# One 32 KB buffer for four users, the output stage's inputs fetched in the attention's last batch, and another order of PE's matmuls in an attention step

## The chip, the cores and the metric

The kernel runs on one core of a Trainium2 chip. The metric is the device time of one execution in microseconds (us): the median of several runs.

## The reference

A layer in float32 over x of 4 x 1024 x 256, with norms and residuals around three parts:

```python
# linear attention, 16 heads of 64
x = _layernorm(x + _L0_attn_ref(x, Wq, bq, Wk, bk, Wv, bv, Wo, bo))
# latent attention, 16 heads of 16, causal
scores = einsum('bqhd,bkhd->bhqk', qq, kk) * scale
probs = softmax(where(causal, scores, finfo.min))
y = einsum('bhqk,bkhd->bqhd', probs, v).reshape(B, S, H)
x = x + y @ W_o
# router and experts: one shared, 2 of 7 routed per token
xn = rmsnorm(x, w_ln2)
logits = xn @ W_router + routing_bias
x = x + shared(xn) + combined(xn, top_k(sigmoid(logits), 2))
x = _layernorm(x_in + x)
```

## The kernel before

The program has four blocks of code one behind the other, with a barrier of all engines between them: `linear_attention`, `latent_and_softmax`, `output_and_router` and `experts`. Inside a block each engine (SyncE for the transfers, POOL, ACT, DVE, PE) has its own list of instructions, written out by hand; the order in that list is the order of execution, and engines meet only through semaphores.

`latent_and_softmax` first makes queries and keys as three bf16 parts (`part`, stored to DRAM) and then runs the softmax attention. That goes over 4 batches and, in each, over 4 groups of 4 heads. A group is 12 steps (`Y_STEPS`, k = 0 to 11): for a block of 128 keys, the scores of 4 heads against up to 512 queries (line 1195, with a mask matmul on the diagonal, L1198), each into one of three PSUM banks in turn; ACT takes the exponential into `pt` (L1104); and PE multiplies the previous step's `pt` with the values (L1179, `weighted_sum`). The scores of head j wait until the exponential three before has freed the bank (`e_ready`).

The row maxima that the exponential needs are found one or two groups ahead by units (`unit`, L1138 with the mask L1141), 24 to a group and two to a step. A unit fills one of two double banks `psA`, and DVE reduces it (L1047). The unit two later waits for that (`max_used`). In step 8 PE turns the finished maxima of the next group (`transpose_maxima`, L1158), ACT copies them, and SyncE moves them into rows of `qs` (`store_maxima`, L959); PE waits for these rows at step 0 of the next group (`m_in`).

SyncE's list in the attention is, per group: load the inputs of a group three ahead (L946, L948), store the first half of y (L965), store the maxima, store the second half. Before the last batch it also clears the DRAM rows `x_slots` (L983, two transfers of 4864 KB each).

`output_and_router` goes over 8 blocks t of 512 tokens. SyncE loads y into the single buffer `yT` (L1484 for the first, `load_y` for the others), the rows of `x1` into `acc` (the tensor `sums`), the output weights, the router's weights, norm weights and bias (`wo`, `wr`, `ln2`, `rb`), and the raw weights of an expert per block (`load_w`, two buffers). POOL makes the identity (L1505 to L1510). PE transposes `yT` (L1653), DVE divides by the softmax sums (L1587, L1589), PE transposes again (L1643) and multiplies with `wo` (L1684), DVE adds `x1` (L1596), and so on to the norm and the router. DVE's list begins with the router's weights times `ln2` (L1581), behind a wait for all four of the small inputs:

```python
dve.wait_ge(w_in, 4 * DMA)
dve.wait_ge(const_ready, 5)
for c in range(DC):
    dve.tensor_scalar(wr2[:, c, :], wr[:, c, :], ln2[:, c:c + 1], None,
```

`experts` then runs 108 tiles of 128 rows through the experts, with rings of buffers for rows in and out.

Of the kernel before, what the change touches and what calls it, by code (L numbers as in the profile page):

```python
# [37 lines left out]
def linear_attention(nc, x, Wq, bq, Wk, bk, Wv, bv, Wo, bo, x1):  # L38
# [25 lines left out]
    with ExitStack() as ctx:  # L64
# [22 lines left out]
        qf = sb("qf", [P, PAIRS, S])  # L87
# [448 lines left out]
def latent_projections(nc, x1, w_ln1, W_kvd, W_qd, W_ku, W_qu, W_vu, W_ropeq, W_ropek, rope, qp, kp, v_dram, ctx, ring_ctx, spare):  # L536
# [29 lines left out]
    xT = sb("xnT", [P, DC, S])  # L566
# [4 lines left out]
    part = sb("part", [P, 4, 3, S], BF16)  # L571
# [293 lines left out]
def softmax_attention(nc, qp, kp, v_dram, y_dram, slots, ctx, pt, latent):  # L865
# [84 lines left out]
    def sync(sp):  # L950
# [168 lines left out]
    def tensor(pe):  # L1119
# [63 lines left out]
        def group(b, g, first, last):  # L1183
            for k, (qh, i) in enumerate(Y_STEPS):
# [7 lines left out]
                for j in range(GH):  # L1192
# [229 lines left out]
def output_and_router(nc, y_dram, x1, W_o, w_ln2, W_router, routing_bias,  # L1422
                      Wg_s, Wu_s, Wd_s, Wg_r, Wu_r, Wd_r, wgu_hi, wgu_lo, wd, xn_all, acc, logit, route):

    with ExitStack() as ctx:
# [688 lines left out]
```

## Time and profile before

| | us |
|---|---|
| median of 3 runs | 1713.02 |
| lowest and highest | 1711.16 and 1715.92 |
| the profiled execution, its own time | 1713.39 |
| its span, first to last instruction | 1711.7 |
| PE busy | 1491.7 (87%) |
| DVE busy | 1019.1 (60%) |
| ACT busy | 744.2 (43%) |
| POOL busy | 323.0 (19%) |

The attention's groups run from about 750 to 1265 us after the span's start, `output_and_router` from 1269 to 1398, `experts` from 1398 to the end. A row of the profile names the line, the engine and the operation, what is written and read, how many instructions it merges, and in square brackets how long the engine had been idle and what released it. PE is the matmul side of TensorE, PEld its weight loads, SPq the queue of SyncE. Matmuls are pipelined: the distance between two starts tells how long one occupies PE, its duration is longer.

### The profile page before, as it was taken

The page shows a single profiled execution, that of the slowest core. Times are in us where ns is not written, and L with a number is a line of the kernel's source. Part 1 is how long each engine was busy: PE and PEld are TensorE (multiplying, and loading weights), DVE is VectorE, ACT ScalarE, POOL GpSimd, SP SyncE. Part 2 cuts the span into 40 slices and gives each one's busy share as a digit, 9 for nine tenths or more (in the row PEclk, how much of TensorE's full clock was granted, in tenths as well). Part 3 has the DMA queues.
Part 4 walks back from the last instruction along what each step waited for, and adds up shares of the span by engine and source line. Part 5 has one row for each costly group of instructions (what it writes and reads, how often), then busy time and mean ns, then how long its engine had stood idle before and what let it go on. Part 6 is the DMA issues. An engine that isn't in the chain of part 4 may idle for free. (4 is left out here: it accounts for less than half of the span.)

```text
span 1711.7 us, 25951 instructions
## 1 busy us (share of the span) xinstructions
PE 1491.7 (87%) x8924; PEld 995.9 (58%) x8924; DVE 1019.1 (60%) x1829; ACT 744.2 (43%) x1771; POOL 323.0 (19%) x399
## 2 busy tenths in 40 slices
PE   6999999999998368489999999994968779999993
PEld 5677777777777234134444444441326667888882
DVE  6536436437523288666767767763505657558776
ACT  3512412412410244036676666763754333555543
POOL 3100100100100243100000000000005577405336
PEclk9999999999998689579999999996988879999997
DMA  4000100100100355652432433463025413535434
GB/s 138 25 25 1 49 25 0 49 25 0 50 1 0 108 199 227 151 167 65 95 92 69 107 76 81 101 231 84 14 85 187 166 59 130 169 104 168 138 95 133
DMA packets 101542, 157.95 MB, mean 92 GB/s; under 512 B 14348, under 2 KB 76172, under 8 KB 97852
## 3 DMA queue, kind: packets, MB, share of 16 engines
q1 hardware_dynamic: 95148, 139.75, 27.3%
q0 software_dynamic: 6144, 16.79, 3.1%
q8 instruction: 64, 1.05, 0.2%
q14 instruction: 42, 0.34, 0.1%
q10 hardware_dynamic: 144, 0.02, 0.0%
HBM read 89.97 MB, written 66.06 MB: 91 GB/s over the span
## 5 line engine op out<-in xcount | busy, mean ns | idle before, releaser
L1047 DVE TENSOR_REDUCE sm_mx<-sm_psMax 128x2 f32<-128x1024 f32 (+3 forms) x384 | 353.5, 954 | 173.8 <-PE sm_psMax L1141 90.1
L1104 ACT ACTIVATE pt<-sm_psS 128x512 f32<-128x512 f32 (+3 forms) x768 | 328.0, 494 | 187.2 <-PE sm_psS L1198 146.0
L1195 PE MATMUL sm_psS<-sm_qs,sm_ks 99*128 99x512 bf16 (+3 forms) x768 | 213.3, 333 | 33.6 <-DMA sm_qs<-sm_mt 30.2
L1138 PE MATMUL sm_psMax<-sm_ks,sm_qs 96*128 96x512 bf16 (+3 forms) x768 | 216.1, 345 | 25.8 <-DMA sm_vp<-v_rows 20.5
L1195 PEld LDWEIGHTS sm_psS<-sm_qs,sm_ks 99*128 99x128 bf16 x768 | 69.2, 98 | 202.5 <-ACT pt L1104 127.0
L1179 PE MATMUL sm_psO<-pt,sm_vp 128*32 128x512 f32 (+3 forms) x1536 | 163.7, 499 | 0.4 <-ACT sm_yb L1086 0.4
L1138 PEld LDWEIGHTS sm_psMax<-sm_ks,sm_qs 96*128 96x128 bf16 x768 | 73.1, 101 | 83.4 <-issue 26.5
L515 PE MATMUL psX<-kx,qf 128*128 128x256 f32 x512 | 116.4, 390 | 0.0
L463 PE MATMUL psX<-xs,kf 128*128 128x257 f32 x512 | 115.9, 380 | 0.0
L515 PEld LDWEIGHTS psX<-kx,qf 128*128 128x128 f32 x512 | 100.2, 196 | 15.1
L1141 PE MATMUL sm_psMax<-sm_mask,sm_ident 128*128 128x128 bf16 x512 | 107.6, 229 | 0.0
L1198 PE MATMUL sm_psS<-sm_mask_t,sm_ident 128*128 128x128 bf16 x512 | 104.9, 222 | 0.0
L463 PEld LDWEIGHTS psX<-xs,kf 128*128 128x128 f32 x512 | 96.5, 190 | 13.9
L1014 POOL TENSOR_TENSOR sm_neg<-sm_zero,sm_mx 128x32 f32<-128x32 f32 x16 | 4.3, 268 | 504.9 <-DVE sm_mx L1052 504.9
L1857 ACT ACTIVATE ex_silu<-ex_psG 128x256 f32<-128x256 f32 x108 | 41.4, 383 | 126.1 <-PE ex_psG L2022 126.1
L237 ACT ACTIVATE ke<-psQ,bq_c 128x512 f32<-128x512 f32 x64 | 44.1, 689 | 116.0 <-PE psQ L402 112.2
L220 ACT ACTIVATE ke<-ku,neg 128x512 f32<-128x512 f32 x64 | 45.9, 724 | 100.9 <-DVE ku L319 100.9
L1819 POOL DMA_INDIRECT ex_y_back<-y_slots,slot_of x64 | 62.0, 969 | 138.9 <-DMA y_slots<-ex_y_rows 120.7
L1901 DVE TENSOR_TENSOR ex_hidden<-ex_silu,ex_psG 128x256 f32<-128x256 f32 x108 | 44.5, 412 | 73.0 <-ACT ex_silu L1857 72.7
L2020 PE MATMUL ex_psG<-gate_up_hi,ex_xT_hi 128*128 (+1 forms) x216 | 86.7, 401 | 0.6 <-DVE ex_xT_lo L1894 0.5
L2022 PE MATMUL ex_psG<-gate_up_hi,ex_xT_lo 128*128 (+1 forms) x216 | 86.4, 400 | 0.0
L2021 PE MATMUL ex_psG<-gate_up_lo,ex_xT_hi 128*128 (+1 forms) x216 | 86.2, 399 | 0.0
(265 smaller groups left out, 2843.4 us busy)
## 6 DMA issues: line engine op xcount, KB each, us to landing
x_slots<-sm_clear SPq DMA_DIRECT2D x2, 4864.0 KB, 24.6
ex_xg<-x_slots SPq DMA_DIRECT2D x76, 128.0 KB, 2.1
y_slots<-ex_y_rows SPq DMA_DIRECT2D x76, 128.0 KB
v_rows<-lp_vs SPq DMA_DIRECT2D x4, 2048.0 KB, 11.2
sm_vp<-v_rows SPq DMA_DIRECT2D x16, 512.0 KB
y_cols<-sm_yb SPq DMA_DIRECT2D x32, 256.0 KB, 3.5
rt_yT<-y_cols SPq DMA_DIRECT2D x8, 1024.0 KB, 6.7
k_parts<-lp_part SPq DMA_DIRECT2D x24, 256.0 KB, 2.4
```

The lines of the kernel that those rows point to most:

```text
L463: last = pe.matmul(psX[i % 2][:, 0:XW], kf[:, t, s * P:(s + 1) * P], xs[:, t, :], start=t == 0, stop=t == ST - 1)
L515: last = pe.matmul(psX[i % 2][:, 0:D], qf[:, p, t * P:(t + 1) * P], mm[:, p, :], start=p == 0, stop=p == PAIRS - 1)
L1047: dve.tensor_reduce(mx[par][:, part, i, 2 * jj:2 * jj + 2], psA[u % 2][:, :, 0:w], AX.X, ALU.max).then_inc(max_used, 1)
L1104: nc.scalar.activation(pt[:, k % 3, j, 0:n], psB[(k * GH + j) % 3][:, 0:n], ACT.Exp).then_inc(e_ready, 1)
L1138: last = pe.matmul(psA[u % 2][:, a, 0:w], q[0:QK_ROWS, j, i * P:(i + 1) * P], kk[0:QK_ROWS, j, part * HALF:part * HALF + w], start=True, s ...
L1141: last = pe.matmul(psA[u % 2][:, a, w - P:w], ident[:], mask[:], start=False, stop=True)
L1179: last = pe.matmul(psO[VW * j:VW * (j + 1), q0 - HALF * qh:HALF], vp[g % NG][:, i, VW * j:VW * (j + 1)], pt[:, k % 3, j, 0:n], start=i == ...
L1195: done = pe.matmul(psB[(k * GH + j) % 3][:, 0:n], ks[g][:, j, i * P:(i + 1) * P], qs[g][:, j, q0:q0 + n], start=True, stop=not diagonal)
L1198: done = pe.matmul(psB[(k * GH + j) % 3][:, 0:P], ident[:], mask_t[:], start=False, stop=True)
L2020: pe.matmul(psG[n % 2][:], xT_hi[:, n % 2, c, :], hi, start=c == 0, stop=False)
L2021: pe.matmul(psG[n % 2][:], xT_hi[:, n % 2, c, :], lo, start=False, stop=False)
L2022: last = pe.matmul(psG[n % 2][:], xT_lo[:, n % 2, c, :], hi, start=False, stop=c == DC - 1)
```

## The change

`qf` is allocated once for the whole program (8192 floats on each partition, 32 KB) and seen as `flat`. The first block uses it as before; the second puts the bf16 parts and the transposed x into it; the third its inputs (`yT`, `w_raw`, `wo`, `wr`, `ln2`, `rb`) and two working tiles; the fourth its rings and small tiles. The inputs of the third block that do not depend on the last batch are loaded in the second block: after the second group of the last batch SyncE issues eight transfers. What the third block's queue loads first is now `x1`, then the weights of the first routed expert, then the second `yT`. Besides, the units of maxima stand behind heads 0 and 2 of a step instead of 1 and 3.

```diff
@@ softmax_attention, SyncE
         for g in range(NG):
             group(B - 1, g, True)
+            if g == 1:
+                sp.wait_ge(y_out[0], NG * DMA + 1)
+                inputs.load(sp)
@@ softmax_attention, PE, in group()
                     if len(us) == 3 and j >= 1:
                         unit(b, g + ahead, us[j - 1])
-                    elif len(us) == 2 and j % 2 == 1 and not (last and g + ahead >= NG):
+                    elif len(us) == 2 and j % 2 == 0 and not (last and g + ahead >= NG):
                         unit(b, g + ahead, us[j // 2])
@@ latent_projections
-    xT = sb("xnT", [P, DC, S])
+    xT = flat[:, 6 * S:8 * S].rearrange("p (c s) -> p c s", s=S)
-    part = sb("part", [P, 4, 3, S], BF16)
+    part = flat[:, 0:6 * S].bitcast(BF16).rearrange("p (j i s) -> p j i s", i=3, s=S)
@@ new
+def output_inputs(nc, ctx, flat, y_dram, W_o, w_ln2, W_router, routing_bias, Wg_s, Wu_s, Wd_s):
...
+    yT = part(NG * HALF).rearrange("p (g t) -> p g t", t=HALF)
+    w_raw = part(6 * DC * D).rearrange("p (i j c n) -> p i j c n", j=3, c=DC, n=D)
+    wo = part(DC * D).rearrange("p (c n) -> p c n", n=D)
+    wr = part(DC * ER).rearrange("p (c n) -> p c n", n=ER)
+    ln2, rb = part(DC), part(ER)
+    x2s, yn = (part(TT * D).rearrange("p (s d) -> p s d", d=D) for _ in range(2))
...
+    def load(sp):
+        sp.dma_start(yT, y_dram.rearrange("b h g p t -> (b h) p g t")[0]).then_inc(y_in, DMA)
+        sp.dma_start(wo, W_o.rearrange("(c p) n -> p c n", p=P)).then_inc(w_in, DMA)
+        sp.dma_start(wr, W_router.rearrange("(c p) n -> p c n", p=P)).then_inc(w_in, DMA)
+        sp.dma_start(ln2, w_ln2.rearrange("(c p) -> p c", p=P), allow_slow_non_contiguous=True).then_inc(w_in, DMA)
+        sp.dma_start(rb, routing_bias.partition_broadcast(P)).then_inc(w_in, DMA)
+        for j, w in enumerate((Wg_s, Wu_s, Wd_s)):
+            sp.dma_start(w_raw[:, 0, j], w.rearrange("(c p) n -> p c n", p=P)).then_inc(raw_in[0], DMA)
@@ output_and_router, SyncE
-            sp.dma_start(yT[:], y_dram.rearrange("b h g p t -> (b h) p g t")[0]).then_inc(y_in, DMA)
             sp.dma_start(acc[:, 0:TT, :], rows(x1, 0)).then_inc(x1_in[0], DMA)
-            sp.dma_start(wo[:], W_o.rearrange("(c p) n -> p c n", p=P)).then_inc(w_in, DMA)
-            sp.dma_start(wr[:], W_router.rearrange("(c p) n -> p c n", p=P)).then_inc(w_in, DMA)
-            sp.dma_start(ln2[:], w_ln2.rearrange("(c p) -> p c", p=P), allow_slow_non_contiguous=True).then_inc(w_in, DMA)
-            sp.dma_start(rb[:], routing_bias.partition_broadcast(P)).then_inc(w_in, DMA)
-            load_w(0)
+            load_w(1)
             load_y(1)
             sp.dma_start(acc[:, TT:2 * TT, :], rows(x1, 1)).then_inc(x1_in[1], DMA)
-            load_w(1)
@@ experts
-        xg = sb("xg", [P, XRING, D])
+        rows = flat.rearrange("p (n d) -> p n d", d=D)
+        yg, rows = rows[:, 0:GRING], rows[:, GRING:]
+        xg, rows = rows[:, 0:XRING], rows[:, XRING:]
+        y, rows = rows[:, 0:YRING], rows[:, YRING:]
...
```

PE's list in step 6 of a group, before (`sm_psS` are scores, `sm_psMax` a unit of maxima with its masks, `sm_psO` the weighted sum):

```order
L1195 MATMUL sm_psS<-sm_qs,sm_ks 128x512 x2
L1138 MATMUL sm_psMax<-sm_ks,sm_qs 128x128
L1141 MATMUL sm_psMax<-sm_mask,sm_ident 128x128
L1138 MATMUL sm_psMax<-sm_ks,sm_qs 128x128
L1141 MATMUL sm_psMax<-sm_mask,sm_ident 128x128
L1195 MATMUL sm_psS<-sm_qs,sm_ks 128x512 x2
L1138 MATMUL sm_psMax<-sm_ks,sm_qs 128x128
L1141 MATMUL sm_psMax<-sm_mask,sm_ident 128x128
L1138 MATMUL sm_psMax<-sm_ks,sm_qs 128x128
L1141 MATMUL sm_psMax<-sm_mask,sm_ident 128x128
L1179 MATMUL sm_psO<-pt,sm_vp 32x512 x4
```

and the same step after the change:

```order
L1197 MATMUL sm_psS<-sm_qs,sm_ks 128x512
L1140 MATMUL sm_psMax<-sm_ks,sm_qs 128x128
L1143 MATMUL sm_psMax<-sm_mask,sm_ident 128x128
L1140 MATMUL sm_psMax<-sm_ks,sm_qs 128x128
L1143 MATMUL sm_psMax<-sm_mask,sm_ident 128x128
L1197 MATMUL sm_psS<-sm_qs,sm_ks 128x512 x2
L1140 MATMUL sm_psMax<-sm_ks,sm_qs 128x128
L1143 MATMUL sm_psMax<-sm_mask,sm_ident 128x128
L1140 MATMUL sm_psMax<-sm_ks,sm_qs 128x128
L1143 MATMUL sm_psMax<-sm_mask,sm_ident 128x128
L1197 MATMUL sm_psS<-sm_qs,sm_ks 128x512
L1181 MATMUL sm_psO<-pt,sm_vp 32x512 x4
```

Each unit moved one score matmul forward: the first stands behind head 0, the second behind head 2, and head 3 behind both.

SyncE's list around the end of the attention, before (the branch L1225 is the end of the block):

```order
L965 DMA y_cols<-sm_yb 128x512 x2
L959 DMA sm_qs<-sm_mt 1x32x128 x3
L965 DMA y_cols<-sm_yb 128x512 x3
L1225 UNCONDITIONAL_BRANCH
L1469 UNCONDITIONAL_BRANCH
L1484 DMA rt_yT<-y_cols 128x4x512
L1485 DMA sums<-x_rows 128x4x256
L1486 DMA rt_wo<-in_L_ffn_W_o_dram 128x2x256
L1487 DMA rt_wr<-in_L_ffn_W_router_dram 128x2x7
L1488 DMA rt_ln<-in_L_ffn_w_ln_dram 128x2x1
L1489 DMA rt_rb<-in_L_ffn_routing_bias_dram 128x7
L1478 DMA rt_w_raw<-in_L_ffn_Wg_s_dram 128x2x256
```

with the change, in the last batch:

```order
L964 DMA y_cols<-sm_yb 128x512
L1449 DMA qf<-y_cols 128x4x512
L1450 DMA qf<-in_L_ffn_W_o_dram 128x2x256
L1451 DMA qf<-in_L_ffn_W_router_dram 128x2x7
L1452 DMA qf<-in_L_ffn_w_ln_dram 128x2x1
L1453 DMA qf<-in_L_ffn_routing_bias_dram 128x7
L1455 DMA qf<-in_L_ffn_Wg_s_dram 128x2x256
L1455 DMA qf<-in_L_ffn_Wu_s_dram 128x2x256
L1455 DMA qf<-in_L_ffn_Wd_s_dram 128x2x256
L964 DMA y_cols<-sm_yb 128x512
L958 DMA sm_qs<-sm_mt 1x32x128 x3
L964 DMA y_cols<-sm_yb 128x512 x3
```

and behind that, to the end of the block (L1227) and into the next:

```order
L1227 UNCONDITIONAL_BRANCH
L1498 UNCONDITIONAL_BRANCH
L1512 DMA sums<-x_rows 128x4x256
L1506 DMA qf<-in_L_ffn_Wg_r_dram 128x2x256
L1506 DMA qf<-in_L_ffn_Wu_r_dram 128x2x256
L1506 DMA qf<-in_L_ffn_Wd_r_dram 128x2x256
L1510 DMA qf<-y_cols 128x4x512
L1515 DMA sums<-x_rows 128x4x256
```

The eight loads stand behind the store of the second group's second half and ahead of the third group's stores; the next block's list begins with `sums`, that is `x1`.

## Rows read from the trace of the kernel before

**Rows 1.** The page, part 1: busy time of each engine over the span.

```profile
PE 1491.7 (87%) x8924; PEld 995.9 (58%) x8924; DVE 1019.1 (60%) x1829; ACT 744.2 (43%) x1771; POOL 323.0 (19%) x399
```

**Rows 2.** The windows view, one whole group of the attention; columns as its first line names them.

```profile
core 0: us, PE busy (x) PEld busy (x) DVE busy (x) ACT busy (x) POOL busy (x), PEclk, DMA share, GB/s
...
936.10:967.26 31.16, 30.98 (x261) 13.78 (x258) 22.26 (x25) 21.48 (x51) 1.26 (x5) 1.00 0.37 86
```

**Rows 3.** PE in the timeline, step 6 of that group: start us, us, what.

```profile
951.03 0.60 PE L1195 MATMUL sm_psS<-sm_qs,sm_ks 99*128 99x512 bf16 x2
...
951.70 0.79 PE L1195 MATMUL sm_psS<-sm_qs,sm_ks 99*128 99x512 bf16 x2
```

**Rows 4.** The page, part 5: weight loads of the score matmuls, all groups, and what they waited for.

```profile
L1195 PEld LDWEIGHTS sm_psS<-sm_qs,sm_ks 99*128 99x128 bf16 x768 | 69.2, 98 | 202.5 <-ACT pt L1104 127.0
```

**Rows 5.** The timeline of PE, step 7 of the same group.

```profile
954.44 0.69 PE L1195 MATMUL sm_psS<-sm_qs,sm_ks 99*128 99x512 bf16 x2
```

**Rows 6.** The timeline of PE in step 8, then that of DVE.

```profile
958.34 0.22 PE L1141 MATMUL sm_psMax<-sm_mask,sm_ident 128*128 128x128 bf16 x1
958.71 0.23 PE L1158 MATMUL sm_psMax<-sm_ident,sm_nb 128*96 128x128 bf16 x1
957.60 1.96 DVE L1047 TENSOR_REDUCE sm_mx<-sm_psMax 128x2 f32<-128x768 f32 x2 [1.41 <-PE sm_psMax L1141]
```

**Rows 7.** The timeline of PE in step 11.

```profile
965.93 0.22 PE L1198 MATMUL sm_psS<-sm_mask_t,sm_ident 128*128 128x128 bf16 x1
966.05 0.23 PE L1195 MATMUL sm_psS<-sm_qs,sm_ks 99*128 99x128 bf16 x1
966.12 0.22 PE L1198 MATMUL sm_psS<-sm_mask_t,sm_ident 128*128 128x128 bf16 x1
966.36 0.23 PE L1138 MATMUL sm_psMax<-sm_ks,sm_qs 96*128 96x128 bf16 x1
```

**Rows 8.** The timeline of SyncE at the start of the last batch, then PE after it.

```profile
1127.17 11.00 SPq L983 DMA_DIRECT2D x_slots<-sm_clear  x2
...
1158.74 1.91 SPq L959 DMA_DIRECT2D sm_qs<-sm_mt  x3
...
1178.92 0.61 PE L1195 MATMUL sm_psS<-sm_qs,sm_ks 99*128 99x512 bf16 x1 [24.86 <-DMA sm_qs<-sm_mt]
```

**Rows 9.** The timeline of SyncE late in the last batch.

```profile
1216.20 9.80 SPq L965 DMA_DIRECT2D y_cols<-sm_yb  x2
...
1234.67 1.78 SPq L959 DMA_DIRECT2D sm_qs<-sm_mt  x3
```

**Rows 10.** The timeline of all engines from the attention's end into the next stage.

```profile
1264.96 0.86 PE L1179 MATMUL sm_psO<-pt,sm_vp 128*32 128x256 f32 x16
...
1269.05 0.37 SPq L1484 DMA_DIRECT2D rt_yT<-y_cols  x1
...
1269.53 0.29 POOL L1510 TENSOR_SCALAR_AFFINE_SELECT rt_ident<-rt_ident 128x128 f32<-128x128 f32 x1
...
1274.41 1.94 PE L1653 MATMUL rt_psY<-rt_ident,rt_yT 128*128 128x128 f32 x8 [8.59 <-DMA rt_yT<-y_cols]
1278.32 0.36 DVE L1581 TENSOR_SCALAR rt_wr<-rt_wr,rt_ln 128x7 f32<-128x7 f32 x2 [50.47 <-DMA rt_rb<-_L_ffn_routing_bias_dram]
...
1285.02 0.76 DVE L1596 TENSOR_TENSOR rt_x2s<-rt_psW,sums 128x256 f32<-128x256 f32 x2 [2.94 <-PE rt_psW L1684]
...
1287.17 1.09 PE L1653 MATMUL rt_psY<-rt_ident,rt_yT 128*128 128x128 f32 x8 [0.53 <-DMA rt_yT<-y_cols]
```

**Rows 11.** The view of line L1485 (first `sums` transfer, one): issue to landing.

```profile
DMA to landing us min/median/max: 6.4/6.4/6.4
```

**Rows 12.** The windows view; after the five engines' busy times, the granted clock.

```profile
1156.50:1183.70 27.20, 4.78 (x21) 1.77 (x22) 1.95 (x2) 2.26 (x4) 0.00 (x0) 0.50 0.43 99
...
1265.00:1274.40 9.40, 0.83 (x17) 0.29 (x17) 0.00 (x0) 0.89 (x3) 1.90 (x17) 0.72 0.49 179
1274.40:1283.00 8.60, 5.58 (x25) 4.75 (x25) 2.90 (x10) 0.59 (x1) 0.00 (x0) 0.52 0.53 149
```

More of the change, by code:

```diff
@@ L862, with softmax_attention @@
 Y_STEPS = [(0, i) for i in range(4)] + [(1, i) for i in range(ST)]
-def softmax_attention(nc, qp, kp, v_dram, y_dram, slots, ctx, pt, latent):
+def softmax_attention(nc, qp, kp, v_dram, y_dram, slots, ctx, pt, latent, inputs):
     UN, SN = len(Y_UNITS), len(Y_STEPS)
@@ L1419, in routing, with sem, part, output_and_router @@
     return Routing(constants, shares, top_first, top_second, counts, ranks, bases, slots, tile_map, l_used, scattered, scatter)
-def output_and_router(nc, y_dram, x1, W_o, w_ln2, W_router, routing_bias,
-                      Wg_s, Wu_s, Wd_s, Wg_r, Wu_r, Wd_r, wgu_hi, wgu_lo, wd, xn_all, acc, logit, route):
+OutputInputs = namedtuple("OutputInputs", "yT w_raw wo wr ln2 rb x2s yn y_in w_in raw_in load")
+def output_inputs(nc, ctx, flat, y_dram, W_o, w_ln2, W_router, routing_bias, Wg_s, Wu_s, Wd_s):
+    def sem(name):
+        return ctx.enter_context(nc.semaphore("rt_" + name))
+    used = 0
+    def part(n):
+        nonlocal used
+        t = flat[:, used:used + n]
+        used += (n + 7) // 8 * 8
+        return t
+    yT = part(NG * HALF).rearrange("p (g t) -> p g t", t=HALF)
[4 more added lines that the diff above has]
+    x2s, yn = (part(TT * D).rearrange("p (s d) -> p s d", d=D) for _ in range(2))
+    y_in, w_in, raw_in = sem("y_in"), sem("w4_in"), [sem(f"raw_in{i}") for i in range(2)]
+    def load(sp):
[6 more added lines that the diff above has]
+            sp.dma_start(w_raw[:, 0, j], w.rearrange("(c p) n -> p c n", p=P)).then_inc(raw_in[0], DMA)
+    return OutputInputs(yT, w_raw, wo, wr, ln2, rb, x2s, yn, y_in, w_in, raw_in, load)
+def output_and_router(nc, y_dram, x1, inputs, Wg_r, Wu_r, Wd_r, wgu_hi, wgu_lo, wd, xn_all, acc, logit, route):
     with ExitStack() as ctx:
@@ L1702, with experts @@
 STORE_LAG = 4
-def experts(nc, slots, y_slots, wgu_hi, wgu_lo, wd, xn_all, acc, sw, idx, tile_e, route, out):
+def experts(nc, flat, slots, y_slots, wgu_hi, wgu_lo, wd, xn_all, acc, sw, idx, tile_e, route, out):
     N = NCOL + NTILE
@@ L2001, in turn_x @@
                 for c in range(DC):
[L2002 removed]
+                    last = pe.transpose(psX[n % 2][:, c * P:(c + 1) * P], src[:, c * P:(c + 1) * P], ident)
                 last.then_inc(x_turned, 1)
@@ new lines, in layer, with sb @@
+    with ExitStack() as whole:
+        qf = whole.enter_context(nc.sbuf_tensor("qf", [P, PAIRS, S], F32))
+        flat = qf[:].rearrange("p a s -> p (a s)")
+        inputs = output_inputs(nc, whole, flat, y_cols, W_o, w_ln2, W_router, routing_bias, Wg_s, Wu_s, Wd_s)
+        linear_attention(nc, x, Wq, bq, Wk, bk, Wv, bv, Wo, bo, x1, qf)
+        latent_and_softmax(nc, x1, w_ln1, W_kvd, W_qd, W_ku, W_qu, W_vu, W_ropeq, W_ropek, rope, qp, kp, v_rows, y_cols, slots, flat, inputs)
+        with ExitStack() as ctx:
+            def sb(name, shape, dt=F32):
+                return ctx.enter_context(nc.sbuf_tensor(name, shape, dt))
+            wgu_hi, wgu_lo = (sb(f"gate_up_{part}", [P, NE, DC, 2, D], F32R) for part in ("hi", "lo"))
+            wd = sb("down_parts", [P, NE, DC, 2, D], F32R)
+            xn_all, acc = sb("x2_norm", [P, NCOL, D]), sb("sums", [P, NCOL, D])
+            sw, idx = sb("shares", [P, TOPK, NCOL]), sb("slot_of", [P, TOPK, NCOL], U32)
+            tile_e = sb("tile_expert", [1, NTILE], I32)
+            logit = sb("logits", [P, NCOL, ER])
+            route = routing(nc, ctx, logit, xn_all, sw, idx, tile_e, slots)
+            output_and_router(nc, y_cols, x1, inputs, Wg_r, Wu_r, Wd_r, wgu_hi, wgu_lo, wd, xn_all, acc, logit, route)
+            experts(nc, flat, slots, y_slots, wgu_hi, wgu_lo, wd, xn_all, acc, sw, idx, tile_e, route, out)
```

67 lines of the change are left out of this document (19 added, 48 removed).

## The prediction

> **What bounds the kernel now.** I read four views in this order: the busy times of the page, the windows view of one group of the attention, PE's timeline inside that group, and the timeline from the end of the attention into the output stage. The page [rows 1] shows PE busy for 87% of the span. In a whole group of the attention it is nearly full: 30.98 of 31.16 us at the full clock, while DVE is busy 22.26 and ACT 21.48 us [rows 2]. So in the attention only what takes time out of PE's own sequence counts, and since a busy matmul may be one that waits, I looked for it in the distances between starts. At the handover nobody is full: PE's last `sm_psO` matmuls start at 1264.96, and its next matmul at 1274.41, released by a DMA [rows 10].
>
> The Trainium skill (Perfetto Trace Analysis, Identifying the Most-Contended Engine) says that matmul busy time misleads and that weight loads are the better measure. By weight loads PE is at 13.78 of 31.16 us, 44%, so DVE would be the fullest engine and PE's order worth nothing; the sum would then be 1705.0 (rival B). The starts follow each other at stream length, which speaks against that.
>
> **The shared buffer.** `qf`, the parts, the inputs and the rings are live in different blocks, each after a barrier, except that the inputs are written in the attention's last batch, when the parts have long been stored. No instruction is added for it, tile sizes and shapes of transfers stay, and `yT` was one buffer before too. I take 0. A gain or loss has no row; both ends are 0, since no wait is added but one that the first batch's stores have met long ago.
>
> **The order inside a step.** A step has four score matmuls S0 to S3, two units of maxima Ua and Ub, and a weighted sum W. Before: S0 S1 Ua S2 S3 Ub W. Now: S0 Ua S1 S2 Ub S3 W. The same instructions, so only waits can change. S3 reuses the bank of S0 and waits for the exponential of S0; it now stands behind both units instead of one.
> - Step 6 (units of 128 columns). The first pair of S takes 0.60 us, the second 0.79 [rows 3]: S3 waits 0.19 for ACT, as the page's row of such waits says in general [rows 4]. Ub is two matmuls of 128 and two masks, four starts some 0.06 apart [rows 7], so 0.24: the wait goes. Gain 0.18.
> - Step 7. The second pair takes 0.69 [rows 5], 0.09 over 0.60; Ub is longer than that. Gain 0.08.
> - Step 8. The turned maxima (L1158) need DVE to have reduced Ua, the bank's last user. That reduction starts at 957.60 and is half of 1.96, so ends near 958.56; L1158 starts at 958.71, 0.37 after the mask before it, where 0.06 is the usual distance [rows 6]. Ua now stands behind S0 alone, one S with its mask (0.28) sooner, and so does its reduction. Gain 0.28 of the 0.31.
> - Step 11. S3 waits 0.06 (0.12 instead of 0.06 after the mask), and Ub 0.18 (966.12 to 966.36, against 0.06), for the reduction of the preceding Ub [rows 7]. The first goes, the second stays, because Ub and that reduction both come about one S sooner. Gain 0.05.
>
> That is 0.59 a group. Groups that have these units: twelve of batches 0 to 2 and two of batch 3. In the first group of batch 3 the gain is lost: there PE waits 24.86 us for the maxima's transfer, behind the clearing of `x_slots`, whose start (1127.17) lies near that group's beginning [rows 8]. A PE that arrives sooner waits longer. 13 x 0.59 = 7.7 us.
> What it may cost: S3 and its exponential come one Ub later. W of a step runs in the next one, behind S3, so it has a whole step; S2 waits for the exponential of the S3 before, and all of W lies between. DVE is 71% busy and a unit follows the unit two before it at the same distance as now. Ends: 0 (the waits move to other places) and 13 x 0.83 = 10.8 (all five go: 0.19, 0.09, 0.31, 0.06 and 0.18).
>
> **The loads in the last batch.** Eight issues move in front of the last-but-two output store. That queue is free there: the two stores take from 1216.20 to 1226.00, nearly all of it the wait for the second, and the next maxima go at 1234.67 [rows 9]. Eight issues at 0.6 us, a third of the 1.78 of the maxima's three [rows 9], are 4.8 us, done by 1221.3. Cover for the bytes (1 MB `yT`, 256 KB `W_o`, 768 KB weights, 2.0 MB): PE needs the maxima issued at 1234.67 only when its last group begins, two groups after 1178.92, near 1178.92 + 2 x 31.16 = 1241. Cost 0.
>
> **The handover.** Before, after the barrier: `yT` issued 1269.05, PE 1274.41; DVE starts at 1278.32, when `rb`, sixth in the queue, has landed [rows 10]. DVE is the later one, and everything behind it (division, transposes, `x2s` at 1285.02) hangs on it. Now both have landed. What remains is the identity, a POOL select of 0.29 us from 1269.53, so 1269.82. PE starts at 1269.9. DVE's first reciprocal needs four transposes: at PE's present pace, 1.94 us for eight, somewhat over half of that, 1.1 us; so 1271.0, where it was 1278.6 (1278.32 and the short scalings). Gain 7.6 us. Next late: `x1`, first in the queue now, issued 1269.1; its landing took 6.4 us behind other transfers [rows 11], so 1275.5 at the latest, against 1285.02 - 7.6 = 1277.4 for its reader. Then the next `yT`, issued at the same distance behind PE as before. The stage goes from block to block by waits between engines, all relative to the first, so the 7.6 us should arrive at the end. Ends: 3.6 (only 1274.41 to about 1270, and DVE finds another wait) and 9.
>
> **The clock there.** PE's granted clock is 0.72 on average over 1265.0 to 1274.4 and 0.52 to 1283 [rows 12]: full up to about 1269.1, then half, that is 1.2 GHz. PE would begin at 1269.9, just after that fall. In the wait of rows 8 the clock stayed at half up to 1183.7, so 4.8 us after PE resumed with dense work; here it took over 8, with PE waiting for DVE in between. Now PE's work is denser, so I take 0.8 us. Ends: 0, and all three rounds of transposes at full speed, 1.09 instead of 1.94 us each [rows 10], 2.6.
>
> **Sum.** The profiled execution took 1713.4 us (span 1711.7 and 1.7 around it), 0.4 over the median of 1713.0. 1713.4 - 7.7 - 7.6 - 0.8 = **1697.3 us**.
>
> **Rivals.**
> A. The forecast: 1697.3.
> B. Only the handover pays; the waits of PE in the steps move to the units, because DVE frees a bank no sooner. For it: step 11 waits on DVE already. Against: four of the five waits are on things that come sooner or are asked for later. 1713.4 - 7.6 - 0.8 = 1705.0.
> C. Only the order pays; the output stage's first block waits for something else (`x1`, or the first weights of a routed expert, now ahead of the second `yT`). For it: the queue still starts at 1269. Against: the margin of 1.9 us above. 1713.4 - 7.7 = 1705.7.
> D. The shorter idle time at the handover keeps PE at 2.4 GHz: 2.6 instead of 0.8, and all of the order's 0.83 a group: 1713.4 - 10.8 - 7.6 - 2.6 = 1692.4. The Trainium skill (TensorE: Matmul & The Clock Gate, The HAM clock gate) says that the array is throttled when idle and that activity releases it, which fits; the trace shows the fall just before PE's new start, not whether it would come.
> E. Slower: the 2 MB block the maxima of the last group as the clearing does now. The clearing was issued at 1127.17, and PE was released at 1178.92, 51.8 us later [rows 8]. Loads issued at 1216.5 with the same delay would release PE at 1268.3 instead of 1241, 27 us lost, and the time would be 1697.3 + 27 = 1724. It decides against the change once the release is later than 1241 + 16 = 1257, the 16 us being what A gains. Against: the two clearing transfers write 9.7 MB, five times as much.
> F. The change moves no time: the barrier or the identity is late and the waits stay: 1713.
>
> **How the numbers follow.** A 0.66, B 0.10, C 0.08, D 0.08, E 0.04, F 0.04. The likeliest gives 1697.3. A's own range is 1694 to 1701. The 8 in 10 take in A, D and B, to just short of C: 1692 to 1705. A measurement of this kernel tells 0.3%, 5.1 us, from no change: faster is below 1707.9. A to D lie there: 0.92, less 0.01 for C or B with less gain. Within 0.3%: F and that, 0.05. Slower: E, 0.04.
>
> **What would show it.** In the profile after: a group of 30.5 to 30.6 us instead of 31.16; the second pair of S gone as a pair, with no S3 behind ACT in steps 6 and 7; L1158's counterpart 0.06 to 0.1 behind the matmul before it; PE's wait in batch 3 still near 25 us; no wait of the last group on maxima; PE less than 1 us behind the identity's select, and the first `x2s` some 8 us sooner after the barrier. Wrong if groups stay at 31.1 (B), if DVE's first reciprocal comes late or the stage's length from the barrier on is the same (C), or if PE waits before the last group (E).

## The result and the profile after

| | us |
|---|---|
| changed kernel, median of 5 runs | 1696.44 (1695.34 to 1697.65) |
| kernel before, median of 5 runs beside it | 1713.02 (1707.71 to 1715.92) |
| ratio, 95% interval | 0.9906 (0.9886 to 0.9926) |
| the profiled execution, and its span | 1697.65 and 1695.9 |

The forecast was 1697.3. The changed kernel is faster by 0.94%, some 16 us (12.7 to 19.5 by the interval).

**The groups.** The page, part 1, then part 5's row of the score matmuls' weight loads:

```profile
PE 1484.0 (88%) x8924; PEld 999.9 (59%) x8924; DVE 1020.5 (60%) x1829; ACT 755.8 (45%) x1771; POOL 323.4 (19%) x399
...
L1197 PEld LDWEIGHTS sm_psS<-sm_qs,sm_ks 99*128 99x128 bf16 x768 | 72.6, 97 | 197.2 <-ACT pt L1106 122.1
```

The same instructions are there (x8924), and PE is busy 7.7 us less [rows 1], 6.2 of them in the twelve groups at the full clock from the first to the last batch (373.5 us long before, 365.6 after): time that was counted as busy was waiting. The idle time of the row of weight loads hardly tells it (202.5 before [rows 4]). The windows view of one whole group, from one weighted sum to its like in the next group (columns as in [rows 2]):

```profile
930.95:961.42 30.47, 30.43 (x260) 14.02 (x258) 22.31 (x26) 22.26 (x51) 1.27 (x5) 1.00 0.38 88
```

30.47 us instead of about 31.1. S is a score matmul, U a unit of maxima, W the weighted sum, as in the prediction. In the timeline of PE, step 6 and step 8 of a group, then DVE in step 8 (start us, us, what):

```profile
946.36 0.39 PE L1197 MATMUL sm_psS<-sm_qs,sm_ks 99*128 99x512 bf16 x1
...
946.83 0.59 PE L1197 MATMUL sm_psS<-sm_qs,sm_ks 99*128 99x512 bf16 x2
...
947.49 0.38 PE L1197 MATMUL sm_psS<-sm_qs,sm_ks 99*128 99x512 bf16 x1
...
953.40 0.22 PE L1200 MATMUL sm_psS<-sm_mask_t,sm_ident 128*128 128x128 bf16 x1
953.48 0.23 PE L1160 MATMUL sm_psMax<-sm_ident,sm_nb 128*96 128x128 bf16 x1
953.64 1.07 PE L1181 MATMUL sm_psO<-pt,sm_vp 128*32 128x512 f32 x8
...
952.38 1.96 DVE L1049 TENSOR_REDUCE sm_mx<-sm_psMax 128x2 f32<-128x768 f32 x2 [1.35 <-PE sm_psMax L1143]
```

The pair of S is now S1 and S2 and takes 0.59, where S2 and S3 took 0.79 [rows 3]; S3 stands alone behind Ub. The turned maxima start 0.08 after the mask ahead of them, not 0.37 [rows 6]. DVE still releases them (its reduction starts 1.10 before them, and 1.11 it was), but that reduction now begins earlier, counted by PE's list, so that 0.03 of the wait is left. In step 11 one wait stays, that of Ub:

```profile
960.71 0.22 PE L1200 MATMUL sm_psS<-sm_mask_t,sm_ident 128*128 128x128 bf16 x1
960.97 0.23 PE L1140 MATMUL sm_psMax<-sm_ks,sm_qs 96*128 96x128 bf16 x1
```

0.26 us lie between the starts, so 0.20 over the usual 0.06.

**SyncE in the last batch** (timeline):

```profile
1118.62 11.00 SPq L982 DMA_DIRECT2D x_slots<-sm_clear  x2
...
1150.23 1.92 SPq L958 DMA_DIRECT2D sm_qs<-sm_mt  x3
...
1207.71 0.44 SPq L1449 DMA_DIRECT2D qf<-y_cols  x1
...
1209.32 0.78 SPq L1452 DMA_DIRECT2D qf<-in_L_ffn_w_ln_dram  x1
...
1211.65 0.47 SPq L1455 DMA_DIRECT2D qf<-in_L_ffn_Wd_s_dram  x1
1216.77 0.34 SPq L964 DMA_DIRECT2D y_cols<-sm_yb  x1
1225.78 1.78 SPq L958 DMA_DIRECT2D sm_qs<-sm_mt  x3
```

The issues of the eight loads take 4.4 us of the queue and end 4.7 us before the next store. By the trace the last of the loads has landed at 1217.9, before the next group's maxima are issued (1225.78); these have landed at 1228.8, and the last group begins at 1231.2. PE's timeline has one long wait in that batch, the one behind the clearing; before the last group it has none:

```profile
1170.38 0.61 PE L1197 MATMUL sm_psS<-sm_qs,sm_ks 99*128 99x512 bf16 x1 [25.53 <-DMA sm_qs<-sm_mt]
```

**The handover** (timeline of all engines, from the barrier on):

```profile
1260.17 0.21 POOL L1527 MEMSET rt_ident<- 128x128 f32 x1 [39.78 <-POOLq L1227]
...
1260.63 0.29 POOL L1532 TENSOR_SCALAR_AFFINE_SELECT rt_ident<-rt_ident 128x128 f32<-128x128 f32 x1
...
1260.98 3.65 PE L1675 MATMUL rt_psY<-rt_ident,qf 128*128 128x128 f32 x16 [4.05 <-POOL rt_ident L1532]
1261.04 0.64 DVE L1603 TENSOR_SCALAR rt_wr<-qf 128x7 f32<-128x7 f32 x2 [42.30 <-POOL rt_ident L1532]
...
1261.89 0.26 DVE L1609 RECIPROCAL rt_rden<-rt_psY 128x16 f32<-128x16 f32 x1 [0.21 <-PE rt_psY L1675]
...
1268.01 0.75 DVE L1618 TENSOR_TENSOR qf<-rt_psW,sums 128x256 f32<-128x256 f32 x2 [2.63 <-PE rt_psW L1706]
...
1270.98 1.09 PE L1675 MATMUL rt_psY<-rt_ident,qf 128*128 128x128 f32 x8 [1.35 <-DMA qf<-y_cols]
```

PE and DVE both wait for the identity now, no longer for DMAs [rows 10], and PE starts 0.06 us behind the select's end. The first `x2s` comes 7.84 us after the identity's first memset, where before it came 15.96 after it (1285.02 against 1269.06). `x1` made nobody wait: `x2s` was released by PE. The second block's transposes wait 1.35 for their `yT`, 0.8 more than before. So the gain that is 8.12 us at the first `x2s` is 7.3 at these transposes (10.81 us after the memset instead of 18.11).

The windows view; the granted clock stands after the five busy times:

```profile
1251.80:1261.20 9.40, 4.94 (x54) 1.97 (x53) 0.16 (x2) 3.98 (x13) 0.88 (x12) 1.00 0.07 28
1261.20:1265.00 3.80, 3.80 (x20) 3.24 (x18) 2.82 (x10) 0.00 (x0) 1.03 (x7) 0.55 0.89 294
1265.00:1270.00 5.00, 4.36 (x22) 3.38 (x20) 1.47 (x4) 2.08 (x6) 0.00 (x0) 1.00 0.95 316
...
1420.00:1440.00 20.00, 17.02 (x81) 14.06 (x80) 9.95 (x28) 5.85 (x18) 15.28 (x16) 0.83 0.46 159
```

The clock is full during PE's 4.05 us of idling, falls to half (1.2 GHz) at 1261.3, 0.3 us after PE has begun again, and is full again from 1264.7. Before, the half clock lasted from 1269.1 to 1282.7 [rows 12]. The last row belongs to the experts, below.

**Where the time went.** Four stretches of each profiled execution, all from start times in the traces: the attention from the first turned maxima to the last (15 distances), from the last to the first memset of the output stage, the output stage up to the experts' first matmul (`ex_psX`), and the experts up to the span's end. "One group" is the median distance between two groups' turned maxima.

| kernel | one group | attention | to the memset | output stage | experts |
|---|---|---|---|---|---|
| before | 31.12 | 498.9 | 35.7 | 130.0 | 312.6 |
| changed | 30.47 | 490.6 | 35.7 | 121.2 | 314.5 |
| order only | 30.47 | 491.3 | 35.7 | 128.4 | 312.1 |
| loads only | 31.12 | 498.6 | 35.7 | 119.7 | 313.4 |
| shared buffer only | 31.12 | 498.6 | 35.7 | 130.2 | 313.6 |
| units behind heads 0 and 3 | 30.63 | 491.6 | 35.7 | 119.6 | 313.2 |
| units behind heads 1 and 2 | 31.33 | 500.8 | 35.7 | 119.3 | 316.4 |
| small loads late | 30.47 | 490.8 | 35.7 | 128.0 | 313.8 |
| loads ahead of the last maxima | 30.47 | 490.3 | 42.6 | 120.9 | 311.7 |
| clearing in pieces | 30.47 | 462.5 | 35.7 | 124.6 | 314.5 |

The attention gives 8.3 and the output stage 8.8; the experts' stage took 1.9 more. Their sum, 15.2, and 0.6 from the start of the attention make the 15.8 of the spans.

### The profile page after: what moved, and what is told of

The parts are those of the page before. It is cut to its first block and busy times, and to the rows that moved or that the text cites. A ratio compares the mean times of both kernels' runs of the same rounds, so it can differ in the third digit from the quotient of the medians.

```text
span 1695.9 us, 25951 instructions
## 1 busy us (share of the span) xinstructions
PE 1484.0 (88%) x8924; PEld 999.9 (59%) x8924; DVE 1020.5 (60%) x1829; ACT 755.8 (45%) x1771; POOL 323.4 (19%) x399
## 5 line engine op out<-in xcount | busy, mean ns | idle before, releaser
L1106 ACT ACTIVATE pt<-sm_psS 128x512 f32<-128x512 f32 (+3 forms) x768 | 340.3, 494 | 168.3 <-PE sm_psS L1200 131.9
L1197 PE MATMUL sm_psS<-sm_qs,sm_ks 99*128 99x512 bf16 (+3 forms) x768 | 229.4, 332 | 34.1 <-DMA sm_qs<-sm_mt 31.0
L1197 PEld LDWEIGHTS sm_psS<-sm_qs,sm_ks 99*128 99x128 bf16 x768 | 72.6, 97 | 197.2 <-ACT pt L1106 122.1
L514 PEld LDWEIGHTS psX<-kx,qf 128*128 128x128 f32 x512 | 100.1, 196 | 15.2
L1879 ACT ACTIVATE qf<-ex_psG 128x256 f32<-128x256 f32 x108 | 41.5, 385 | 126.9 <-PE ex_psG L2044 126.9
L1923 DVE TENSOR_TENSOR qf<-qf,ex_psG 128x256 f32<-128x256 f32 x108 | 44.5, 412 | 73.8 <-ACT qf L1879 73.7
L1841 POOL DMA_INDIRECT qf<-y_slots,slot_of x64 | 62.1, 971 | 140.6 <-DMA y_slots<-qf 122.5
## 6 DMA issues: line engine op xcount, KB each, us to landing
qf<-x_slots SPq DMA_DIRECT2D x76, 128.0 KB, 2.1
y_slots<-qf SPq DMA_DIRECT2D x76, 128.0 KB
```

The source lines that it names most:

```text
L514: last = pe.matmul(psX[i % 2][:, 0:D], qf[:, p, t * P:(t + 1) * P], mm[:, p, :], start=p == 0, stop=p == PAIRS - 1)
L1106: nc.scalar.activation(pt[:, k % 3, j, 0:n], psB[(k * GH + j) % 3][:, 0:n], ACT.Exp).then_inc(e_ready, 1)
L1197: done = pe.matmul(psB[(k * GH + j) % 3][:, 0:n], ks[g][:, j, i * P:(i + 1) * P], qs[g][:, j, q0:q0 + n], start=True, stop=not diagonal)
```

## The experiments

They ran on two chips. On the first (the order alone, the loads alone, the heads 0 and 3, the small loads late) the kernel before took 1712.39 (median of 11 runs), on the second (the other four) 1714.68 (median of 21). A ratio is always to the kernel before on the same chip, with its 95% interval; microseconds "by the ratios" are differences of ratios times 1713, and two ratios leave them uncertain by 3 to 5 us. Where the stages of the profiles say it more closely, they are given beside it.

### The order alone

The kernel before with one edit:

```diff
-                    elif len(us) == 2 and j % 2 == 1 and not (last and g + ahead >= NG):
+                    elif len(us) == 2 and j % 2 == 0 and not (last and g + ahead >= NG):
```

> The kernel before with nothing changed but the place of the units in a step (behind heads 0 and 2). Theory (waits of PE inside the steps go, 0.6 to 0.65 us in each of 13 groups): 7.7 to 8.5 us faster, near 1705, the group period 30.5 us instead of 31.16, the handover as before (PE 5.3 us behind the issue of yT). Rival (the order is worth nothing, the handover carries all 16 us): 1713.

Measured: 1705.88 us (1703.40 to 1706.75), ratio 0.9954 (0.9941 to 0.9967), some 7.9 us less. The group is 30.47 us. The handover is the old one, and the output stage's length nearly so (128.4 against 130.0; the shared buffer alone, with the same handover, has 130.2, so such a length is good to about 2 us). In the timeline, PE at the clearing's wait, then DVE at the handover:

```profile
1174.22 0.61 PE L1195 MATMUL sm_psS<-sm_qs,sm_ks 99*128 99x512 bf16 x1 [25.31 <-DMA sm_qs<-sm_mt]
...
1273.75 0.36 DVE L1581 TENSOR_SCALAR rt_wr<-rt_wr,rt_ln 128x7 f32<-128x7 f32 x2 [50.62 <-DMA rt_rb<-_L_ffn_routing_bias_dram]
```

The wait in batch 3 has grown by 0.45 us (24.86 before), so what that group saved is given back there. Rival B, by which the order pays nothing, is out.

### The loads alone

The changed kernel with the old order, `j % 2 == 1`.

> The changed kernel with the units back behind heads 1 and 3. Theory (two independent gains): groups of 31.16 us again, PE less than 1 us behind the identity in the output stage, 8 to 9 us faster than before, near 1705. Rival (the two parts need each other or overlap): the time is not the sum of this one's gain and that of e1.

Measured: 1704.58 us (1702.20 to 1706.92), ratio 0.9952 (0.9940 to 0.9965), some 8.2 us less, as forecast. The group is 31.12 us, the output stage 119.7. The timeline at the handover:

```profile
1268.92 0.29 POOL L1532 TENSOR_SCALAR_AFFINE_SELECT rt_ident<-rt_ident 128x128 f32<-128x128 f32 x1
...
1269.26 1.97 PE L1675 MATMUL rt_psY<-rt_ident,qf 128*128 128x128 f32 x8 [4.04 <-POOL rt_ident L1532]
...
1270.42 0.26 DVE L1609 RECIPROCAL rt_rden<-rt_psY 128x16 f32<-128x16 f32 x1 [0.46 <-PE rt_psY L1675]
```

The same chain as in the changed kernel. 7.9 and 8.2 add up to the 16.1 of the whole change (0.9906 of 1713), so no sign that the two halves touch each other, though each of the three numbers is uncertain by 2 us or more. Rival C, by which only the order pays, is out.

### Units behind heads 0 and 3

The changed kernel, with the order S0 Ua S1 S2 S3 Ub W:

```diff
-                    elif len(us) == 2 and j % 2 == 0 and not (last and g + ahead >= NG):
-                        unit(b, g + ahead, us[j // 2])
+                    elif len(us) == 2 and j in (0, 3) and not (last and g + ahead >= NG):
+                        unit(b, g + ahead, us[j // 3])
```

> The changed kernel with the units behind heads 0 and 3: the first unit as early as in the change, so DVE's reduction ahead of the turned maxima as early too, but head 3 again behind one unit alone. Theory (0.28 of the gain of a group is the turned maxima's wait, some 0.35 the banks freed by ACT): the waits of head 3 in steps 6 and 7 are back (0.18 and 0.08 us), the one in step 8 stays gone, the second unit's wait in step 11 shrinks; groups some 0.1 to 0.3 us longer than in the changed kernel, 2 to 4 us slower than it. Rival (all of the gain comes from head 3 standing behind both units): groups of 31.1 us, 8 us slower than the changed kernel.

Measured: 1698.30 us (1695.82 to 1703.46), ratio 0.9923 (0.9908 to 0.9939), group 30.63 us. PE's timeline, step 6 and step 7:

```profile
949.35 1.01 PE L1197 MATMUL sm_psS<-sm_qs,sm_ks 99*128 99x512 bf16 x3
950.19 0.22 PE L1140 MATMUL sm_psMax<-sm_ks,sm_qs 96*128 96x128 bf16 x1
...
952.09 0.90 PE L1197 MATMUL sm_psS<-sm_qs,sm_ks 99*128 99x512 bf16 x3
952.83 0.27 PE L1140 MATMUL sm_psMax<-sm_ks,sm_qs 96*128 96x256 bf16 x1
```

Starts of S follow each other at 0.215 (947.26 less 946.83, two of them, in the changed kernel). Three should take 0.65; they take 0.84 and 0.74, so S3's waits of 0.19 and 0.09 are back, as sized from [rows 3, 5], while step 8's stays away. In step 11 the trace has the reverse trade: S3's 0.06 is back and Ub's wait of 0.20 is gone, since Ub now stands three S behind Ua. That is why the group grows by 0.16 and not by 0.28. In the whole kernel 0.16 a group is an estimated 2 us; the ratios of this kernel and of the changed one overlap, so the group length shows it and the run times don't.

### Units behind heads 1 and 2

The order S0 S1 Ua S2 Ub S3 W. It takes S3 behind both units, as the change does, but leaves Ua where it was.

```diff
-                    elif len(us) == 2 and j % 2 == 0 and not (last and g + ahead >= NG):
-                        unit(b, g + ahead, us[j // 2])
+                    elif len(us) == 2 and j in (1, 2) and not (last and g + ahead >= NG):
+                        unit(b, g + ahead, us[j - 1])
```

> The changed kernel with the units behind heads 1 and 2: head 3 behind both units, as in the change, but the first unit as late as before and the second close behind it. Theory (DVE's reductions decide as much as ACT's banks): no wait of head 3, but the wait of the turned maxima is back (0.31 us), and the second unit waits for DVE in several steps; groups of about 31.2 us, 8 to 10 us slower than the changed kernel. Rival (standing behind both units is all that counts): groups of 30.5 to 30.8 us.

Measured: 1708.17 us (1706.56 to 1712.62), ratio 0.9966 (0.9953 to 0.9979). The group is 31.33 us, longer than before's 31.12. PE's timeline, step 8:

```profile
960.22 0.22 PE L1200 MATMUL sm_psS<-sm_mask_t,sm_ident 128*128 128x128 bf16 x1
960.59 0.23 PE L1160 MATMUL sm_psMax<-sm_ident,sm_nb 128*96 128x128 bf16 x1
```

The 0.37 of [rows 6] is back to the hundredth, though DVE's list is the same: the units' place in PE's list ahead of the turned maxima counts there. The waits of S3 are gone, but Ub, close behind Ua, now waits more: 0.37 instead of 0.18 in step 11, and in steps with larger units too (0.08 to 0.15), where before it did not. This order alone costs about 2 us in the attention (500.8 against 498.6 with the loads alone); the loads still pay. So S3 behind both units is not enough. The runs with heads 0 and 3 and with heads 1 and 2 together show two needs: Ua one place forward for DVE (0.49 of the 0.65 us come with that alone), and Ub ahead of S3 for ACT, which pays only where Ub does not come closer behind Ua.

### Only the shared buffer

The changed kernel with the old order, the eight loads issued in the output stage in their old places, and the first routed weights behind the second block's inputs again:

```diff
-            if g == 1:
-                sp.wait_ge(y_out[0], NG * DMA + 1)
-                inputs.load(sp)
...
-            sp.dma_start(acc[:, 0:TT, :], rows(x1, 0)).then_inc(x1_in[0], DMA)
-            load_w(1)
+            load_inputs(sp, lambda: sp.dma_start(acc[:, 0:TT, :], rows(x1, 0)).then_inc(x1_in[0], DMA))
             load_y(1)
```

> The changed kernel with the units back behind heads 1 and 3 and with the inputs loaded in the output stage in the old order, so only the shared buffer is left of the change. Theory (sharing adds no wait and no instruction): the time of the kernel before, 1712 to 1713. Rival (the place of the tiles in SBUF or a wait on the shared buffer counts): more than 3 us from it, and then e1 and e2 are not the whole of the change.

Measured: 1713.88 us (12 runs, 1711.15 to 1717.26), ratio 0.9996 (0.9985 to 1.0008). The buffer costs and brings nothing that 12 runs can tell: within 2.6 us less and 1.4 more. It is what makes room for the loads. The rival of this run, that the place of the tiles counts, would have needed more than 3 us. Rival F of the prediction (nothing moves) was out with the result itself.

### The small loads late

The changed kernel, but `wo`, `wr`, `ln2` and `rb` are issued in the output stage, behind the first rows of `x1`; `yT` and the shared expert's weights stay early.

```diff
     def load(sp):
         sp.dma_start(yT, y_dram.rearrange("b h g p t -> (b h) p g t")[0]).then_inc(y_in, DMA)
+        for j, w in enumerate((Wg_s, Wu_s, Wd_s)):
+            sp.dma_start(w_raw[:, 0, j], w.rearrange("(c p) n -> p c n", p=P)).then_inc(raw_in[0], DMA)
+
+    def load_small(sp):
         sp.dma_start(wo, W_o.rearrange("(c p) n -> p c n", p=P)).then_inc(w_in, DMA)
...
             sp.dma_start(acc[:, 0:TT, :], rows(x1, 0)).then_inc(x1_in[0], DMA)
+            load_small(sp)
             load_w(1)
```

> The changed kernel, but of the eight early loads only yT and the shared expert's weights stay early; wo, wr, ln2 and rb are issued in the output stage behind the first x1. Theory (DVE's wait for these small inputs was the later of the two at the handover, not yT): PE starts its first transposes as in the changed kernel, but DVE's first reciprocal waits for rb, fifth in the queue, some 7 us behind the barrier, so 5 to 7 us slower than the changed kernel. Rival (yT was what counted): same time as the changed kernel.

Measured: 1703.61 us (1698.42 to 1705.96), ratio 0.9943 (0.9928 to 0.9957), some 6.3 us slower than the changed kernel by the ratios. The timeline of the handover:

```profile
1261.98 1.35 PE L1678 MATMUL rt_psY<-rt_ident,qf 128*128 128x128 f32 x8 [4.04 <-POOL rt_ident L1535]
...
1267.43 0.36 DVE L1606 TENSOR_SCALAR rt_wr<-qf 128x7 f32<-128x7 f32 x2 [47.67 <-DMA qf<-_L_ffn_routing_bias_dram]
1267.70 0.25 DVE L1612 RECIPROCAL rt_rden<-rt_psY 128x16 f32<-128x16 f32 x1
```

PE starts as early as in the changed kernel, with its 1 MB of y there; DVE waits for a vector of 7 numbers, and the output stage takes 128.0 us, 2.0 less than before and no less than in the order alone (128.4). So 6.8 of the 8.8 us hang on the four small inputs, and the early `yT` alone brings little. That is the prediction's claim that DVE is the later one. DVE is released 6.3 us after the memset here and was released 9.3 after it before: the 1 MB of `yT` in front of the small inputs accounts for about 3 us of that wait, the place behind the barrier for the rest.

### The loads directly ahead of the last maxima

The changed kernel, with the eight loads moved down to the last group's maxima transfer:

```diff
             sp.wait_ge(mt_copied, at(b, g, 1, 2))
+            if b == B - 1 and g == 2:
+                sp.wait_ge(y_out[0], NG * DMA + 1)
+                inputs.load(sp)
             dst, src = qs[(g + 1) % NG], mt[(g + 1) % 2]
```

> The changed kernel with the eight early loads issued at the worst place, directly ahead of the last group's maxima, which PE needs some 6 us after their issue. Theory (2 MB and eight issues delay what is queued behind them by 4.8 us of issue and 5 to 10 us of transfer; at their place in the change they have 24 us of cover): PE waits 4 to 10 us before the last group, and the kernel is slower than the changed one by about as much. Rival E of the prediction (the loads block as the clearing does): 20 us and more. Other rival (the loads cost nothing at any place): same time as the changed kernel.

Measured: 1704.76 us (1702.43 to 1710.33), ratio 0.9952 (0.9933 to 0.9971), about 8 us slower than the changed kernel by the ratios and 6.9 in the profiles' attention and handover. The timelines of SyncE and PE:

```profile
1226.78 0.37 SPq L1449 DMA_DIRECT2D qf<-y_cols  x1
...
1230.91 0.47 SPq L1455 DMA_DIRECT2D qf<-in_L_ffn_Wd_s_dram  x1
1231.42 3.23 SPq L961 DMA_DIRECT2D sm_qs<-sm_mt  x3
...
1238.18 0.61 PE L1197 MATMUL sm_psS<-sm_qs,sm_ks 99*128 99x512 bf16 x1 [5.86 <-DMA sm_qs<-sm_mt]
```

Here rival E's mechanism exists, and its price shows: PE waits 5.86 us, and the clock is at half from 1235.2 to 1242.0; together the way to the output stage is 6.9 us longer (42.6 against 35.7). From the first issue of the loads to PE's release it is 11.4 us, not the 51.8 of the clearing. In the changed kernel the loads begin at 1207.71; with the same 11.4 they are through at 1219.1 (the last one landed at 1217.9), before the maxima are even issued (1225.78) and 12 us before the last group begins (1231.2). That is the cover by which the prediction's cost of 0 held.

### The clearing in pieces

The changed kernel's longest wait of PE is not part of the change. To measure what it costs, the clearing (2 x 4864 KB in front of batch 3's inputs) is cut into 14 pieces of at most 768 KB, one behind each of the first 14 groups. `n_clears` is their number.

```diff
+        pieces = [(rows, lo, min(lo + 6, rows.shape[0] // P)) for rows in slots for lo in range(0, rows.shape[0] // P, 6)]
...
+        sp.wait_ge(clear_ready, 1)
         for b in range(B - 1):
...
-        sp.wait_ge(clear_ready, 1)
-        for rows in slots:
-            n_rows = rows.shape[0] // P
-            sp.dma_start(rows.rearrange("(n p) d -> p n d", p=P),
-                         clear[:].unsqueeze(1).broadcast_to([P, n_rows, D])).then_inc(cleared, DMA)
+                clear_piece()
         for g in range(NG):
             group(B - 1, g, True)
+            clear_piece()
```

> The changed kernel with the clearing of x_slots cut into 14 pieces of at most 768 KB, one behind each of the first 14 groups, instead of two transfers of 4864 KB ahead of the last batch. Theory (PE's 25 us before the second group of the last batch are the maxima's transfer behind the clearing, and the first group's gain is lost in them): that wait is gone, the clock stays full there, the distance between the turned maxima is 30.5 us in batch 3 too, 27 to 29 us faster than the changed kernel, near 1668. Rival (the wait comes from the loads of that group's inputs and the stores, which stay): the wait stays above 10 us; or the pieces delay the maxima of their groups and groups grow.

Measured: 1673.31 us (1671.55 to 1675.88), ratio 0.9756 (0.9738 to 0.9775). It is the fastest kernel of the study, 26 us below the changed one by the ratios and 22 by the spans of the profiled executions. The forecast of 27 to 29 held for the attention (28.1), not for the whole. The timeline of SyncE, and the windows view of the first group of batch 3:

```profile
1121.39 0.43 SPq L983 DMA_DIRECT2D x_slots<-sm_clear  x1
1121.87 2.59 SPq L945 DMA_DIRECT2D sm_qs<-q_parts  x3
...
1139.98 1.82 SPq L958 DMA_DIRECT2D sm_qs<-sm_mt  x3
...
1151.84 0.44 SPq L983 DMA_DIRECT2D x_slots<-sm_clear  x1
```

```profile
1139.04:1169.51 30.47, 30.43 (x260) 14.01 (x258) 22.31 (x26) 22.26 (x52) 1.26 (x5) 1.00 0.16 55
```

That group takes 30.47 like all others, at the full clock, where it took 58.64 in the changed kernel. Two parts can be told apart by the traces: the maxima were issued 31.6 us after the clearing in the changed kernel (1118.62 to 1150.23), because SyncE's issues behind it were held up, and are issued 18.6 us after the piece here; and the last of them took 18.8 us from its issue to its landing there, and takes 4.8 here. The attention is 28.1 us shorter; 3.4 of them are given back in the output stage (124.6 against 121.2), in which PE has one wait of 4.94 us for DVE up to 1316.5 and the clock is at half from 1314.6 to 1328.3. DVE is at the router's ranking (`ro_hot` and others, to 1314.4) in that time. A wait for DVE at this place of PE's list stands in every kernel of the table, 2.8 to 5.0 us long (2.90 in the changed one, 4.95 before); why it is long in some and short in others was not tested.

## Why the prediction was right

**The sum.** 1697.3 was forecast for the profiled execution and 1697.65 measured; the median is 1696.4. Rival A came true. That the two lie within 0.4 us is in part luck: the order gave 0.6 more than forecast, the output stage 0.4 more, 0.6 came from ahead of the first turned maxima, and the experts' stage took back 1.9.

**The order** (forecast 7.7, measured 8.3 in the attention, 7.9 in the run of the order alone). A group lost 0.65, not 0.59. Steps 6 and 7 gave what [rows 3, 5] say. Step 8 gave 0.28, all but 0.03. In step 11 S3's 0.06 went and Ub's wait stayed, at 0.20. The rest of the difference is a wait of 0.04 in step 3, which the prediction had not listed. Counting 13 groups was right within 1 us (13 x 0.65 is 8.45, measured 8.3), for the reason that the prediction gave and the wait shows: in the first group of batch 3 the gain went into a longer wait, 25.53 against 24.86.

**Rival B** is out by the run of the order alone. Its mechanism, waits that move to the units, does exist: with heads 1 and 2 Ub waits 0.37 for DVE and the group grows to 31.33. The bound that spoke for it no run supports. The Trainium skill (Perfetto Trace Analysis, Identifying the Most-Contended Engine) takes, for TensorE, the share of peak arithmetic that the kernel reaches and the busy share of the weight loads in place of the matmuls' busy time. The weight loads are 14.02 of 30.47 us, and DVE at 22.31 would be the fullest. For the question of what an order is worth this case's trace does not agree, since the same weight loads and the same work of DVE went through in 0.65 us less.

**The handover and the clock** (forecast 7.6 + 0.8, measured 8.1 up to the first `x2s` and 8.8 over the stage). The late input was DVE's, as the small-loads run showed. PE started 0.06 us behind the select. The clock fell, as the forecast assumed against rival D, and it came back 3.7 us after PE's start instead of 8.3.

What the clock is worth can be read from the five kernels that all have this handover and this output stage, and in all of which PE starts 0.81 us after the memset. In the changed one and with the loads ahead of the last maxima the half clock ends 4.5 and 4.6 us after the memset, and the first `x2s` comes at 7.8. With the loads alone and the units behind heads 0 and 3 or 1 and 2 it ends at 6.2 to 6.9, and the first `x2s` comes at 8.4 to 8.7. So the earlier full clock gives 0.6 to 0.9 us there, the size of the prediction's 0.8. It does not reach the end: the second block's transposes start 0.04 to 0.05 us behind the landing of the second `yT` in all five, which is issued 4.4 to 4.7 us after the memset and lands at 10.3 to 10.8 whatever the clock was, and the stage is not shorter with the earlier full clock (121.2 and 120.9) than with the later one (119.3 to 119.7). The prediction had the second `yT` issued "at the same distance behind PE as before" and no wait for it; it was issued 3.7 us behind PE's start instead of 6.9, and its landing then set the second block. Over the whole stage the three kernels with the old handover average 129.5 us and these five 120.1, a gain of 9.4 with 7.2 to 10.9 between single ones; 8.4 lies inside that.

**The loads' cover** held (no wait before the last group), and the run with the loads some 18 us later showed how much of it there was. Rival E's price was mis-sized: from the loads' first issue to PE's release it took 11.4 us where the rival took 51.8, and with the loads in the worst place of the runs the loss was 7 to 8 us, not 27.

**What the prediction lacks** is the experts' stage, which took 314.5 us instead of 312.6 in the profiled runs. In the other kernels of the table it took 312.1 (the order alone, with the old code of the experts) and 311.7 to 316.4 (the seven others with the new code, mean 313.8). So an effect of the change is not shown, and one of about 1.5 us is not excluded; the run of the shared buffer alone, which has the new code, bounds it by its whole time. Part of it can be seen in the timeline, PE's wait for the first scattered rows:

```profile
1426.12 0.66 PE L2024 MATMUL ex_psX<-qf 128*128 128x128 f32 x2 [2.98 <-DMA qf<-x_slots]
```

Before, it was 2.35 us, and the clock stayed full (1.00 over the 20 us around it); here the clock is 0.83 over such 20 us (last row of the windows view above).

## What to carry to other kernels

Where an engine's list is full, look for waits in the distances between starts: a pair of matmuls that takes 0.79 instead of 0.60 holds a wait that the busy time hides. A reordering that takes such waits away pays them back, if it does not bring others: one order took 0.65 us off a group, another, one place away, added 0.21. At a barrier, ask for each engine which transfer it waits for first; here the smallest and sixth in the queue, a vector of 7 numbers, set the time, and fetching the megabyte in front early without it brought about 2 of the 8.8 us. And before a transfer is moved ahead, ask what is queued behind it: 2 MB in front of an idle stretch of the queue cost nothing that the runs show, the same 2 MB in front of the maxima cost about 7 us, and 9.7 MB in front of them cost 28 in the attention, which cutting them into pieces returned.

## What the runs showed of the hardware

PE's clock did not answer to the length of a short wait alone. In the experts' stage PE waited once for the first scattered rows, in every kernel at the same point of its list. After waits of 2.31 to 2.47 us (before, order only, loads only, small loads late, loads ahead of the last maxima) and of 2.92 (shared buffer only) the granted clock stayed full; after 2.35 (heads 0 and 3), 2.82 (clearing in pieces), 2.88 (heads 1 and 2) and 2.98 (changed) it was at half for 3.4 to 6.9 us, and it had fallen 0.2 to 1.0 us before PE began again. The four kernels with the fall took 313.2 to 316.4 us for the experts, the six without it 311.7 to 313.8. What decides it stays open.

After long waits PE came back to the full clock after different times too: 5.6 us after the 25.5 us wait, 3.7 after the 4.05 at the handover, 3.8 after the 5.86 of the late loads. The handover's wait of 4.04 or 4.05 us is the same in seven kernels. In four of them (changed, small loads late, loads ahead of the last maxima, clearing in pieces) the clock fell 0.3 to 0.7 us after PE's new start, in the other three 0.7 to 1.5 us before it.
